# Score products in four parts, and a score mask written by ScalarE, in a pipelined windowed-attention kernel

**Profile.** The page is one execution under the profiler, slowest core; times in us unless marked ns, Lnnn a source line. Parts: engine busy times, 40 slices in busy tenths (PEclk is TensorE's granted clock), DMA queues, the critical chain, the costliest instruction groups (busy, mean ns, idle before and its releaser), DMA issues.

```text
span 1614.2 us, 57270 instructions
## 1 busy us (share of the span) xinstructions
PE 1526.5 (95%) x24512; PEld 1058.9 (66%) x24512; DVE 1328.3 (82%) x2181; ACT 1042.0 (65%) x1843; POOL 1151.1 (71%) x1158
## 2 busy tenths in 40 slices
PE   5789999999999999999999999999999999999986
PEld 4356666667767666666766666666766676676665
DVE  7788888888988888888888777788888888888852
ACT  3566666677666667656766666666766776676652
POOL 4788668777877877776777666677777778778750
PEclk9899999999999999999999999999999999999998
DMA  7021112112212111311121111211131112112111
GB/s 206 1 45 33 27 27 51 27 27 58 60 40 48 43 27 40 73 44 40 26 51 40 40 40 39 61 30 27 39 71 45 40 31 47 27 26 51 27 27 51
DMA packets 50869, 70.69 MB, mean 44 GB/s; under 512 B 9397, under 2 KB 24505, under 8 KB 50617
## 3 DMA queue, kind: packets, MB, share of 16 engines
q1 hardware_dynamic: 48072, 64.41, 17.0%
q10 hardware_dynamic: 2544, 2.62, 0.5%
HBM read 18.77 MB, written 1.05 MB: 12 GB/s over the span
## 4 chain that ended last, share of the span: by engine, by line
PE 90%; issue 4%; POOL 2%; DVE 2%; ACT 1%; DMA 1%; SPq 0%; POOLq 0%; DVEq 0%; ACTq 0%
PE KB L433 32%; PE TQ L447 10%; PE TQ L491 10%; PE M L504 10%; PE SP L464 9%; PE M L538 8%; PE M L552 5%; PE SP L457 3%; POOL T L1032 1%; PE M L523 1%; PE M L514 1%; PE M L412 1%; DMA gates<-in_g_ffn 1%; POOL T L1043 1%; PE M L515 0%
## 5 line engine op out<-in xcount | busy, mean ns | idle before, releaser
L433 PE MATMUL KB<-Wqkv,YT 128*128 128x512 f32 x1152 | 607.9, 624 | 12.3 <-DVE T L859 11.1
L1032 POOL TENSOR_TENSOR T<-T 128x512 f32<-128x512 f32 x384 | 482.9, 1274 | 0.0
L1043 POOL TENSOR_TENSOR T<-T,RN 128x512 f32<-128x512 f32 x384 | 388.4, 1043 | 33.6 <-ACT RN L642 33.6
L717 ACT ACTIVATE SQ<-KB 128x512 f32<-128x512 f32 x384 | 229.5, 598 | 198.9 <-PE KB L433 197.0
L856 DVE TENSOR_TENSOR T<-KB,TA 128x512 f32<-128x512 f32 x384 | 261.8, 682 | 62.0 <-ACT SQ L717 55.6
L1018 POOL TENSOR_TENSOR PB<-PB,RS 128x1024 f32<-128x1024 f32 x96 | 182.6, 1902 | 179.7 <-DVE RS L913 177.7
L870 DVE TENSOR_REDUCE SSQ<-SQ 128x8 f32<-128x512 f32 x384 | 256.1, 678 | 30.5 <-ACT SQ L717 30.5
L859 DVE TENSOR_TENSOR T<-KB,TB 128x512 f32<-128x512 f32 x384 | 261.4, 681 | 0.0
L433 PEld LDWEIGHTS KB<-Wqkv,YT 128*128 128x128 f32 x1152 | 189.9, 192 | 105.4 <-issue 52.8
L447 PEld LDWEIGHTS TQ<-ident,T 128*128 128x128 f32 x1536 | 178.3, 141 | 85.7 <-issue 66.2
L491 PEld LDWEIGHTS TQ<-PW,V 64*64 64x64 f32 x6144 | 141.9, 137 | 134.7 <-issue 126.2
(11 more groups left out here) (74 smaller groups left out, 1789.2 us busy)
## 6 DMA issues: line engine op xcount, KB each, us to landing
PW<-PT SPq DMA_DIRECT2D x336, 128.0 KB, 2.4
Wqkv<-in_L_ffn_Wqkv SPq DMA_DIRECT2D x15, 512.0 KB, 3.8
Wo<-in_L_ffn_Wo SPq DMA_DIRECT2D x6, 512.0 KB, 4.3
PW<-PT SPq DMA_DIRECT2D x48, 64.0 KB, 2.0
W<-in_L_ffn_W SPq DMA_DIRECT2D x6, 341.0 KB
Wqkv<-in_L_ffn_Wqkv ACTq DMA_DIRECT2D x3, 512.0 KB, 9.4
T<-in_ctx ACTq DMA_DIRECT2D x4, 256.0 KB, 6.3
X<-in_x SPq DMA_DIRECT2D x4, 256.0 KB, 5.8
```

Of the source, the lines that this page charges most:

```text
L433: mm(KB[i % 2][:, :], YT[:, t * P:(t + 1) * P], Wqkv[:, layer(n) % 2, c * CH:(c + 1) * CH], start=True, stop=True).then_inc(chunk_mm, 1)
L717: f(SQ[:, i % SQS, :], KB[k % 2][:, :], ACT.Square).then_inc(sq_done, 1)
L1032: tt(v, v, T2[:, (8 * n + i) % T2S, :], ALU.add).then_inc(added, 1)
L1043: tt(v, v, wide(r.rearrange("p (h a) -> p h a", a=1), 2, DH), ALU.mult).then_inc(qk_ready, 1)
```

**Old kernel.**

| what | value |
|---|---|
| measured time, median of 3 | 1604.53 us |
| the profiled execution's own time | 1616.38 us |
| its span | 1614.2 us |
| TensorE products busy, share of the span | 1526.5 us, 95% |
| VectorE / ScalarE / GpSimd busy, share | 82% / 65% / 71% |
| 300 to 600 us: TensorE / VectorE / ScalarE / GpSimd busy | 296.93 / 260.26 / 207.23 / 228.27 us |
| granted TensorE clock, 300 to 600 us | 1.00 of full speed |
| chain that ended last: TensorE's share | 90% |
| in it: score products / mask products | 9% / 3% |
| VectorE, maxima of one tile's scores (L891), mean | 1221 ns |
| ScalarE, copy of 128 x 512 for V (L709), mean | 596 ns |
| idle before: ScalarE square (L717), waiting for TensorE | 197.0 us in total |
| idle before: TensorE L433, waiting for VectorE | 11.1 us in total |

**Reference program.**

```python
qkv = shift_tokens(x) @ Wqkv                      # 128 -> 3 x 1024
q, k = l2norm(q) * qs, l2norm(k) * ksc            # per head; then rotary tables on both
# each window of 32 queries sees its own 32 keys and the 32 before them
sim = einsum('bhwie,bhwje->bhwij', q, look(k)) * 8.0
sim = where(mask, -max, sim)
out = einsum('bhwij,bhwje->bhwie', softmax(sim), look(v))
x = out @ Wo + x
x = ffn(layernorm(shift_tokens(x))) + x           # 128 -> 2 x 341, a * gelu(gate), 341 -> 128
```

**Change tried.** The mask is no longer written by products, but for the very first tile: ScalarE copies it from SBUF into `SP` (`premask`) once VectorE has read the scores before. The 128 score products of a tile are issued in four parts of two blocks each, the first two as soon as the first half of the transposed keys is there. The output projection is issued by tile, in two halves, and the last attention block in two pieces. The third V chunk and the second tile's second Q chunk change places in `CHUNKS`. The lists of all four engines are put in a new order; the roots move on ScalarE from the start of the next step to the end of a step, and two of GpSimd's multiplications move the other way.

```diff
@@ -31,7 +31,7 @@
 EPS = 1e-5
 QK_SCALE = 8.0
 
-CHUNKS = [(0, 0), (0, 1), (0, 2), (0, 3), (1, 0), (0, 4), (0, 5), (1, 1), (1, 4), (1, 5), (1, 2), (1, 3)]
+CHUNKS = [(0, 0), (0, 1), (0, 2), (0, 3), (1, 0), (0, 4), (0, 5), (1, 4), (1, 1), (1, 5), (1, 2), (1, 3)]
 ROPES = [c for c in CHUNKS if c[1] < 4]
 T1S = 12
 T2S = 6
@@ -184,6 +184,7 @@
         p_ready = sem("p_ready")
         p_turned = sem("p_turned")
         pw_in = sem("pw_in")
+        masked = sem("masked")
         pj_mm = sem("pj_mm")
         yc_ready = sem("yc_ready")
         fx_mm = sem("fx_mm")
@@ -368,40 +369,48 @@
             pe.wait_ge(bf_done, 2)
 
             def step(n):
+                project(n - 3, 0)
                 turn_y(n)
-                project(n - 3)
+                project(n - 3, 1)
                 qkv(n, 0)
-                shifted(n - 3)
                 turn(n - 1, 0)
                 qkv(n, 1)
                 turn(n - 1, 1)
+                turn(n - 1, 2)
                 qkv(n, 2)
-                turn(n - 1, 2)
                 turn(n - 1, 3)
+                sims(n - 1, 0, 0)
+                sims(n - 1, 0, 1)
+                turn(n - 1, 4)
+                sims(n - 1, 0, 2)
                 qkv(n, 3)
-                turn(n - 1, 4)
                 turn(n - 1, 5)
-                sims(n - 1, 0)
+                qkv(n, 4)
+                sims(n - 1, 0, 3)
                 attend(n - 2, 0, 0)
-                qkv(n, 4)
+                shifted(n - 3)
                 attend(n - 2, 0, 1)
                 ffn_out_mm(n - 4)
                 turn(n - 1, 6)
                 turn(n - 1, 7)
                 qkv(n, 5)
+                sims(n - 1, 1, 0)
+                sims(n - 1, 1, 1)
+                qkv(n, 6)
+                sims(n - 1, 1, 2)
+                sims(n - 1, 1, 3)
+                qkv(n, 7)
                 turn_xn(n - 3)
-                sims(n - 1, 1)
-                qkv(n, 6)
-                qkv(n, 7)
+                qkv(n, 8)
                 attend(n - 2, 1, 0)
                 ffn_in_mm(n - 3, 0)
-                qkv(n, 8)
-                attend(n - 2, 1, 1)
                 qkv(n, 9)
+                attend(n - 2, 1, 1, 0)
                 ffn_in_mm(n - 3, 1)
-                ffn_in_mm(n - 3, 2)
+                attend(n - 2, 1, 1, 1)
                 qkv(n, 10)
                 qkv(n, 11)
+                ffn_in_mm(n - 3, 2)
 
             def turn_y(n):
                 if not live(n):
@@ -424,12 +433,12 @@
                     after(pe, rope_done, 8 * n)
                 elif i < 7:
                     pe.wait_ge(rope_done, 8 * n + i - 1)
-                elif i < 9:
+                elif i < 10:
                     pe.wait_ge(v_evac, 4 * n + i - 6)
-                elif i == 9:
+                elif i == 10:
                     pe.wait_ge(rope_done, 8 * n + 6)
                 else:
-                    pe.wait_ge(v_evac, 4 * n + i - 7)
+                    pe.wait_ge(v_evac, 4 * n + 4)
                 mm(KB[i % 2][:, :], YT[:, t * P:(t + 1) * P], Wqkv[:, layer(n) % 2, c * CH:(c + 1) * CH],
                    start=True, stop=True).then_inc(chunk_mm, 1)
 
@@ -448,27 +457,35 @@
                               T1[:, (8 * m + g) % T1S, k * P:(k + 1) * P], ident[:, :])
                 last.then_inc(tq_mm, 1)
 
-            def sims(m, t):
-                if not live(m):
-                    return
-                pe.wait_ge(tq_evac, 8 * m + 4 * t + 4)
-                after(pe, s_shifted, 2 * m + t)
-                for a in range(2):
-                    mm(SP[:, a, :, :], identb[:, :], wide(maskb[:, t:t + 1, :], 1, BLK), start=True, stop=False,
-                       skip_group_check=True)
-                for blk in range(BLK):
+            def sims(m, t, part):
+                if not live(m):
+                    return
+                if part == 0:
+                    pe.wait_ge(tq_evac, 8 * m + 4 * t + 3)
+                    if m == 0 and t == 0:
+                        for a in range(2):
+                            mm(SP[:, a, :, :], identb[:, :], wide(maskb[:, t:t + 1, :], 1, BLK), start=True,
+                               stop=False, skip_group_check=True)
+                    else:
+                        pe.wait_ge(masked, 2 * m + t)
+                elif part == 2:
+                    pe.wait_ge(tq_evac, 8 * m + 4 * t + 4)
+                for blk in range(2 * part, 2 * part + 2):
                     for w in range(NWT):
                         for a in range(2):
                             rows = slice(DH * a, DH * a + DH)
                             c = t * P + w * WIN
                             last = mm(SP[WIN * w:WIN * w + WIN, a, blk, :], QT[rows, blk, c:c + WIN],
                                       KT[rows, blk, c:c + 2 * WIN], start=False, stop=True, skip_group_check=True)
-                last.then_inc(sims_mm, 1)
-
-            def attend(m, r, phase):
-                if not live(m):
-                    return
-                if phase:
+                if part == 3:
+                    last.then_inc(sims_mm, 1)
+
+            def attend(m, r, phase, part=None):
+                if not live(m):
+                    return
+                if part == 1:
+                    pass
+                elif phase:
                     pe.wait_ge(at_mm, 2 * m + r + 1)
                 elif r == 0:
                     pe.wait_ge(pw_in, 16 * 8 * (m + 1))
@@ -477,7 +494,7 @@
                 else:
                     either(pe, (m + 1, tq_evac, 8 * (m + 1) + 8), (m, ot_evac, 2 * m + 1))
 
-                for p in range(2):
+                for p in range(2) if part is None else (part,):
                     for k in range(2):
                         for b in range(2):
                             block = BLOCKS[phase][b][k]
@@ -491,19 +508,21 @@
                                 last = mm(o.rearrange("p (w q) -> p w q", q=WIN), V[rows, m % 3, t, h * DH:(h + 1) * DH],
                                           PW[rows, t, 0:columns, i, :], start=(phase + p + k == 0), stop=(phase == 1),
                                           skip_group_check=True)
-                last.then_inc((at_mm, ot_mm)[phase], 1)
-
-            def project(m):
-                if not live(m):
-                    return
-                pe.wait_ge(ot_evac, 2 * m + 2)
-                after(pe, u_done, 3 * m - 1)
-                pe.wait_ge(wo_in, 16 * (layer(m) + 1))
-                for t in range(TILES):
-                    for blk in range(BLK):
-                        last = mm(M0t[:, t, :], OTS[:, blk, t * P:(t + 1) * P], Wo[:, layer(m) % 2, blk, :],
-                                  start=(blk == 0), stop=(blk == BLK - 1))
-                last.then_inc(pj_mm, 1)
+                if part != 0:
+                    last.then_inc((at_mm, ot_mm)[phase], 1)
+
+            def project(m, t):
+                if not live(m):
+                    return
+                if t == 0:
+                    pe.wait_ge(ot_evac, 2 * m + 2)
+                    after(pe, u_done, 3 * m - 1)
+                    pe.wait_ge(wo_in, 16 * (layer(m) + 1))
+                for blk in range(BLK):
+                    last = mm(M0t[:, t, :], OTS[:, blk, t * P:(t + 1) * P], Wo[:, layer(m) % 2, blk, :],
+                              start=(blk == 0), stop=(blk == BLK - 1))
+                if t == TILES - 1:
+                    last.then_inc(pj_mm, 1)
 
             def shifted(q):
                 if not live(q):
@@ -591,38 +610,40 @@
 
             def step(n):
                 evac_y(n)
-                roots(n - 1)
+                premask(n - 1, 0)
                 square(n, 0)
-                low_half(n - 3)
                 evac_turned(n - 1, 0)
                 square(n, 1)
                 evac_turned(n - 1, 1)
-                high_half(n - 3)
-                square(n, 2)
                 evac_turned(n - 1, 2)
                 evac_turned(n - 1, 3)
+                square(n, 2)
+                evac_turned(n - 1, 4)
                 square(n, 3)
-                evac_turned(n - 1, 4)
                 evac_turned(n - 1, 5)
+                square(n, 4)
+                low_half(n - 3)
+                high_half(n - 3)
+                evac_o(n - 2, 0)
+                premask(n - 1, 1)
+                evac_turned(n - 1, 6)
+                exps(n - 1, 0)
+                evac_turned(n - 1, 7)
+                evac_v(n, 0)
                 normalize_xs(n - 3)
-                square(n, 4)
-                evac_o(n - 2, 0)
-                evac_turned(n - 1, 6)
-                evac_turned(n - 1, 7)
-                exps(n - 1, 0)
-                evac_v(n, 0)
                 evac_v(n, 1)
+                evac_v(n, 2)
                 evac_xn(n - 3)
                 square(n, 5)
                 exps(n - 1, 1)
                 gelu(n - 3, 0)
-                evac_v(n, 2)
                 evac_v(n, 3)
+                gelu(n - 3, 1)
                 evac_o(n - 2, 1)
```

(37 more changed lines are left out.)

**After the run.** Change in run time: -2.9%.

The changed kernel takes 1565.22 us (median of 4, 1562.88 to 1565.72), against 1609.01 us for the kernel before in the same runs: ratio 0.971, 95% interval [0.9664, 0.9756]. The profiled execution took 1562.88 us, its span is 1561.1 us. The kernel before scatters more (1600.67 to 1622.48 us over all its runs) than the changed one (1562.88 to 1565.72).

A forecast was written before the change was run, and what follows sets the result against it. The prediction took TensorE's queue to bound the steady part: 1604.5 us, less 50 for the mask products, plus 13 for joins, about 1567 us. It predicted 1566 us, range 1536 to 1606.

The forecast's parts named there:

- TensorE bounds the steady part: From 300 to 600 us TensorE is busy 296.93 of 300 us; whatever leaves its queue should come off the span.
- The mask products cost 0.53 us a pair, 50 us in all: TensorE's queue ahead of the score products: 95 of 96 mask product pairs go, 0.53 us each, 50 us off.
- Seven joins at 0.04 us, 13 us back: Four-part score products and two attention pieces add seven joins between TensorE's pieces a step, 0.04 us each: 13 us back.
- ScalarE has room for the mask writes: Mask writes of 1.02 us, 97 us in all, on ScalarE, 69% busy; second tile's path 3.5 us, about 6.3 available.
- The turn of the step with hardly any slack: At the step's turn ScalarE computes the roots (1.28 us table load, two short operations) before copying the next batch.
- The strongest way to slower: ScalarE, held at the mask write by 87% busy VectorE, delays its copies; TensorE loses 0.94 us a step, near 1650 us.

**Why the prediction was right.**

The prediction gave 1566 us; the kernel takes 1565.22 us. That it came so near is luck: one term of its sum was mis-sized, another was missing, and the two nearly cancel. The main cause of the gain is one that it did not name. TensorE no longer runs out of instructions in the densest stretches, since the score products are spread out; in the profiled executions this is worth 1.33 us a step (mean less shortest step: 1.34 before, 0.01 after). The 0.86 us that the mask products free is used up by the 0.92 us that the cut-up order costs: -1.33 - 0.86 + 0.92 = -1.27 us a step, from 31.80 to 30.53. Between the medians (1609.01 and 1565.22 us) lie 43.8 us. Of these the mask is 41 us off, where the prediction had 50, and the order 44 us on, where it had 13; the 47 us that are left, an estimate by difference, are the gaps, which it had at nothing.

- **TensorE bounds the steady part: right, but it was not full.** I took 296.93 of 300 us busy as a queue without slack. In that stretch it nearly was. Elsewhere steps of the kernel before ran to 35.80 us, with 35.6 us of gaps in TensorE's waits that name no releaser ("issue"), and a granted clock of 0.57 in the four us after a gap of 2.16 us.
- **The mask products cost 0.53 us a pair, 50 us in all: right mechanism, slightly too much.** With them put back, the changed kernel took 1602.68 us, and its step was 31.38 instead of 30.52 us: 0.86 us a step, 41 us in 48. A pair does hold the queue for 0.53 us, but without it the work beside it borders on the small score products and takes about 0.1 us longer.
- **Seven joins at 0.04 us, 13 us back: the term that was mis-sized.** I read it from how far one group's record laps over the next. The new order costs 0.92 us a step, 44 us in all. The count was off too: parts that are issued back to back make no join. There are four cuts. Each puts work of full shape (128x128) between small products (64x32 or 64x64), so that the changes between the two rise from 10 to 18 a step, about 0.1 us for each of the eight. The time lies in the products themselves: a score block in two halves holds the queue for 1.58 instead of 1.41 us; the shift products behind an attention piece take 0.32 instead of 0.22 us; a projection between two score parts takes 1.05 instead of 0.86. That it is the change of shape that costs there is argued from these places; no run changed the shape alone. The Trainium skill, in "TensorEngine Tiling (Array Packing)", Key Properties, says that a change of the tiling mode drains TensorE; by that, the trace agrees, with about 0.1 us at such a place.
- **No term for the gaps: the term that was missing.** The prediction said of the new order only that it reorders. With the four score parts put together again and all else as changed, the kernel took 1627.48 us, with 40.7 us of gaps. With the spreading alone, in the old kernel, the mean step was 0.04 us above the shortest. The proof that it is the supply of instructions is a pair of runs: the old kernel with the mask on ScalarE took 1639.02 us, and with 84 instructions more at the start of TensorE's program that only wait, 1576.53 us. And in all traces of this case, away from start and end, every gap of this kind over 0.25 us (185 of them) stands at a boundary between blocks of 256 instructions and ends 1.20 to 1.67 us after a 16.4 KB packet of the instruction queue has landed.
- **ScalarE has room for the mask writes: right.** A write took 1.02 us, and it ended 1.2 us before the second tile's scores (806.86 against 808.07). In the changed kernel TensorE's waits for ScalarE at the scores are 3.2 us in all. The room was less than counted: from the end of the first scores to the second lie 5.5 us, not 6.3. The 7.2 us that I read for the old order contained a gap of 0.90 us in the supply.
- **The turn of the step with hardly any slack: it held.** TensorE's waits for the copied Y at the first projection were 10.7 us in all, in 4 places, and not in every step.
- **The strongest way to slower (1650 us, ScalarE passing its delay on): not seen, though its number nearly was.** The mask on ScalarE alone gave 1639.02 us, but from gaps in the supply, 77.6 us of them, while its shortest step fell to 29.59 us.

So no part alone brought the whole gain: spreading alone took 1.0135 of the old time, the mask alone 1.0165, all but the mask 0.9957, all together 0.971. The nearest is the mask alone with the 84 waits, 0.9803: much of the gain was to be had by where the block boundaries fall. The new lists seem to belong to it as well. Spreading in the old order made TensorE wait in every step for two copies of ScalarE, 0.69 us; in the changed kernel other work stands there. No run had the new lists alone.

What stays open: why a packet of instructions starts only when it does. In the gap of 2.16 us it started 0.26 us before the gap and took 0.96 us, and 1.45 us more went by until the next product; what these 1.45 us are made of, no run shows. The data transfers are not needed for a gap: with the eight transfers of a step cut to 1/32 the gaps were still 31.3 of 35.6 us, and with the 84 waits they came while the DMA engines were all but idle. How many blocks TensorE holds ahead was not tried either.

**What to carry to other kernels.**

Compare the shortest step with the mean one before pricing a change by what it removes: a mean well above the shortest is a term of its own, and gaps put down to "issue" inside runs of small products point to the supply of instructions. Many small products in one run should be spread between long ones, but not more finely than needed, since each change between small and full shape cost about 0.1 us here; and what is put between must leave the copies that the next piece needs time to land. Where such gaps are there, a kernel's time also hangs on its count of instructions, so that an edit that removes four product instructions a step can lengthen it (1639.02 us here), and one that only adds waits can shorten it (1576.53 us); count the instructions up to the gaps before blaming the edit.

**What the runs showed of the hardware.**

- TensorE's gaps put down to "issue" stand a multiple of 256 of its instructions apart (loads and waits counted), all 185 over 0.25 us away from start and end of eight traces; in a step of 1033 instructions a gap moves back about 4.5 pairs, in one of 1025 half a pair.
- Each of them ended 1.20 to 1.67 us after a 16.4 KB packet of the instruction queue had landed; two such packets never started less than 3.24 us apart, and 256 instructions of small products took 1.41 us.
- 84 instructions that only wait, at the start of TensorE's program, moved the gaps and took the time from 1639.02 to 1576.53 us.
- A gap of 2.16 us was followed by four us at a mean granted clock of 0.57, in which a projection took 2.07 us in place of 1.13.
- A block of 128 score product instructions held the queue for 1.41 us in one piece and for 1.58 us in two.
